# Where attention values get their gate: once into the weight matrix, or at each eviction from PSUM, on another engine

**Profile.** One profiled execution on the slowest core, in us unless ns is written; L12 is line 12 of the kernel. 1 busy time (PEld: TensorE's weight loads), 2 busy tenths in 40 slices (PEclk: granted clock), 3 DMA queues, 4 the chain that ended last, 5 costly groups with the idle time before them and its releaser, 6 DMA issues.

```text
span 468.1 us, 11406 instructions
## 1 busy us (share of the span) xinstructions
PE 402.4 (86%) x2670; PEld 317.6 (68%) x2670; DVE 357.3 (76%) x1182; ACT 293.8 (63%) x762; POOL 253.2 (54%) x342
## 2 busy tenths in 40 slices
PE   2979974099999998579999999889989699999966
PEld 2657852099999998235655666556655458999966
DVE  5738896246666666797999999999996655999954
ACT  2467761045555554366788887888865824999951
POOL 4012777215555555324555676766666690677772
PEclk9999995579999999799999999999999999999997
DMA  8911237778887772242120323000000132333327
GB/s 236 292 37 31 76 81 167 125 183 272 255 243 226 218 201 83 50 117 58 31 69 3 80 59 83 17 6 26 13 11 24 46 105 57 95 96 97 87 67 234
DMA packets 60802, 49.79 MB, mean 106 GB/s; under 512 B 18124, under 2 KB 49933, under 8 KB 60738
## 3 DMA queue, kind: packets, MB, share of 16 engines
q1 hardware_dynamic: 52338, 36.96, 30.5%
q0 software_dynamic: 5056, 8.48, 5.5%
q10 hardware_dynamic: 3344, 3.62, 2.9%
HBM read 37.25 MB, written 13.73 MB: 109 GB/s over the span
## 4 chain that ended last, share of the span: by engine, by line
PE 51%; DVE 24%; issue 11%; ACT 4%; POOL 4%; DMA 4%; SPq 1%; DVEq 0%; ACTq 0%; POOLq 0%
PE bank L1872 9%; PE bank L1851 9%; PE bank L1906 5%; DVE qk_sums L1453 3%; PE bank L1965 3%; DVE sums L1476 3%; DVE work L1490 2%; DVE big L1446 2%; PE bank L2005 2%; POOL sorted_tokens L841 2%; PE bank L1843 2%; PE bank L1929 2%; DVE work L1446 2%; PE bank L1860 2%; PE bank L1862 2%
## 5 line engine op out<-in xcount | busy, mean ns | idle before, releaser
L856 POOL DMA_INDIRECT results<-work x94 | 92.6, 985 | 84.4 <-DVE work L1399 55.6
L1906 PE MATMUL bank<-late,work 128*128 128x512 f32 x192 | 93.7, 618 | 3.1 <-DVE work L1446 1.8
L1029 ACT ACTIVATE work<-bank,mcol 128x128 f32<-128x128 f32 x94 | 43.0, 457 | 38.4 <-PE bank L1843 37.1
L1906 PEld LDWEIGHTS bank<-late,work 128*128 128x128 f32 x192 | 33.9, 196 | 33.6 <-issue 29.6
L1851 PE MATMUL bank<-work,big 128*128 128x128 f32 x376 | 51.4, 281 | 0.0
L1872 PE MATMUL bank<-big,work 128*128 x376 | 50.6, 278 | 0.1
L1851 PEld LDWEIGHTS bank<-work,big 128*128 128x128 f32 x376 | 47.6, 198 | 0.0
L1385 DVE TENSOR_SCALAR work<-bank,b_columns 128x128 f32<-128x128 f32 x94 | 28.7, 347 | 23.8 <-PE bank L1851 23.8
L1872 PEld LDWEIGHTS bank<-big,work 128*128 128x128 f32 x376 | 46.6, 195 | 0.3 <-issue 0.3
L1038 ACT ACTIVATE work<-bank,b_columns 128x128 f32<-128x128 f32 x94 | 29.5, 363 | 27.5 <-PE bank L1851 27.5
L841 POOL DMA_INDIRECT sorted_tokens<-late,router_at x32 | 31.2, 974 | 19.3 <-DVE late L1326 9.8
(11 more groups left out here) (267 smaller groups left out, 1073.5 us busy)
## 6 DMA issues: line engine op xcount, KB each, us to landing
big<-in_W SPq DMA_DIRECT2D x47, 256.0 KB, 3.4
work<-sorted_tokens SPq DMA_DIRECT2D x94, 65.0 KB, 2.9
big<-results SPq DMA_DIRECT2D x14, 256.0 KB, 3.0
big<-in_w SPq DMA_DIRECT2D x48, 56.0 KB
sorted_tokens<-zeros SPq DMA_DIRECT2D x26, 65.0 KB
big<-in_w SPq DMA_DIRECT2D x48, 32.0 KB
results<-work POOLq DMA_INDIRECT x94, 3.0
xres<-in_x SPq DMA_DIRECT2D x4, 256.0 KB, 5.2
```

Of the source, the lines that this page charges most:

```text
L856: pool.indirect_dma_start(ys[l], bass.IndirectOffsetOnAxis(xg[b][:, D:D + 1].bitcast(I32), 0), yo[b], None, bounds_check=TOPK * T - 1, oob ...
L1029: act.activation(xgT[b % 2], bank[:, ends[b % 2], 0:P], ACT.Identity, bias=scale_shift[0], scale=scale_shift[1]).then_inc(e_xTc, 1)
L1906: last = pe.matmul(bank[:, 2 * k + i, :], h3T[b], Wqkvb[:, k * HD + i * 512:k * HD + (i + 1) * 512], start=True, stop=True)
```

**Old kernel.**

- the profiled execution's own time: 469.82 us
- its span: 468.1 us
- TensorE (PE) busy: 402.4 us, 86% of the span
- DVE busy: 357.3 us, 76%
- ACT busy: 293.8 us, 63%
- POOL busy: 253.2 us, 54%

**Reference program.**

```python
ga = (2 * (ga >= 0) - 1) * jnp.maximum(jnp.abs(ga), 0.25)      # 128 gates, from L0_c and L0_wmod; gb likewise
h = _layernorm(x, axis=-1) * (1 + ca) + sa
# x + ga * attention(h): q = h WQ, k = h WK, v = h WV
score = q @ k.T / sqrt(128)
score = score * band            # 64 wide band; outside it the score is 0, not -inf
x = x + ga * (softmax(score) @ v)
h = _layernorm(x, axis=-1) * (1 + cb) + sb
x = x + gb * top2_of_16_experts(h)      # layer 0
# layer 1: a delta-rule attention, then 16 other experts and a shared one, with gates of its own
```

**Patch.**

`WV` is no longer scaled. DVE evicts the values and the extra rows in place of ACT, and multiplies by the gate while it does. The memsets of the extra rows' last column now count into the semaphore `a_wr`, so its numbers move. The columns of layer 1 and `gate_vectors(2, 1, 4)` go from behind the slot table to step 16 of DVE's loop.

```diff
-            def values(g):                      # ACT
-                act.wait_ge(a_vp, g + 1)
-                act.copy(V[:, 4 * g:4 * (g + 1), 0:D],
-                         bank[:, (4, 5, 7, 7)[g], :].rearrange("p (i n) -> p i n", i=4)).then_inc(a_v, 1)
...
-            def outside_rows(g):
...
-                act.activation(ends_of[g // 2][2 * BAND:2 * BAND + 1, 4 * (g % 2):4 * (g % 2) + 4, 0:D],
-                               bank[2 * BAND:2 * BAND + 1, (6, 7, 2, 2)[g], :].rearrange("p (i n) -> p i n", i=4),
-                               ACT.Copy, scale=-1.0).then_inc(a_wr, 1)
...
+            def values(g):                      # DVE
+                dve.wait_ge(a_vp, g + 1)
+                dve.tensor_tensor(V[:, 4 * g:4 * (g + 1), 0:D],
+                                  bank[:, (4, 5, 7, 7)[g], :].rearrange("p (i n) -> p i n", i=4),
+                                  gB[:, 0, 0, :].unsqueeze(1).to_broadcast([P, 4, D]), ALU.mult).then_inc(a_v, 1)
+
+            def last_values():
+                dve.wait_ge(a_vp, NT // 4 + 1)
+                dve.tensor_tensor(V[0:2 * BAND, NT, 0:D], bank[0:2 * BAND, 2, 0:D],
+                                  gB[0:2 * BAND, 0, 0, :], ALU.mult).then_inc(a_v, 1)
...
             gate_vectors(6, 0, 1)
-            dve.wait_ge(ld_attn, 48)
-            dve.tensor_tensor(Wa[:, 2, :], Wa[:, 2, :], gB[:, 0, 0, :], ALU.mult).then_inc(s_mod_used, 1)
...
+            def outside_rows(g):
+
+                half = g // 2
+                dve.wait_ge(a_w, g + 1)
+                if g % 2 == 0:
+                    dve.wait_ge(a_tail, 3)
+                    dve.memset(ends_of[half][2 * BAND:2 * BAND + 1, :, D:D + 1], float(T - WIN)).then_inc(a_wr, 1)
+                dve.scalar_tensor_tensor(ends_of[half][2 * BAND:2 * BAND + 1, 4 * (g % 2):4 * (g % 2) + 4, 0:D],
+                                         bank[2 * BAND:2 * BAND + 1, (6, 7, 2, 2)[g], :].rearrange("p (i n) -> p i n", i=4),
+                                         -1.0, gB[2 * BAND:2 * BAND + 1, 0, 0, :].unsqueeze(1).to_broadcast([1, 4, D]),
+                                         ALU.mult, ALU.mult).then_inc(a_wr, 1)
 
             def beside(s):
                 if s == 0:
                     window_sums()
-                    keys_outside(0)
-                elif s == 9:
-                    keys_outside(1)
+                    values(0)
+                elif s == 1:
+                    values(1)
+                elif s in (2, 3, 8, 14):
+                    outside_rows({2: 0, 3: 1, 8: 2, 14: 3}[s])
+                elif s in (5, 6):
+                    values(s - 3)
+                elif s == 12:
+                    last_values()
+                elif s == 16:
+                    dve.wait_ge(s_mod, 3)
+                    columns(1)
+                    gate_vectors(2, 1, 4)
...
             count_real_slots(0)
-            dve.wait_ge(s_mod, 3)
-            columns(1)
-            gate_vectors(2, 1, 4)
...
             def value_group(g):
-                pe.wait_ge(s_mod_used, 2)
                 pe.wait_ge(a_h, g + 1)
```

More of the change, by code:

```diff
@@ L962, in _ @@
             hidden(3)
-            def values(g):
-                act.wait_ge(a_vp, g + 1)
-                act.copy(V[:, 4 * g:4 * (g + 1), 0:D],
-                         bank[:, (4, 5, 7, 7)[g], :].rearrange("p (i n) -> p i n", i=4)).then_inc(a_v, 1)
-            def last_values():
-                act.wait_ge(a_vp, NT // 4 + 1)
-                act.copy(V[0:2 * BAND, NT, 0:D], bank[0:2 * BAND, 2, 0:D]).then_inc(a_v, 1)
-            def outside_rows(g):
-                act.wait_ge(a_w, g + 1)
-                if g % 2 == 0:
-                    act.wait_ge(a_tail, (3, 7)[g // 2])
-                act.activation(ends_of[g // 2][2 * BAND:2 * BAND + 1, 4 * (g % 2):4 * (g % 2) + 4, 0:D],
-                               bank[2 * BAND:2 * BAND + 1, (6, 7, 2, 2)[g], :].rearrange("p (i n) -> p i n", i=4),
-                               ACT.Copy, scale=-1.0).then_inc(a_wr, 1)
-            def beside(s):
[L983 to L988, removed]
+            def beside(s):
                 if s in (4, 5, 10):
                     keys({4: 1, 5: 2, 10: 3}[s])
-                if s in (5, 6):
-                    values(s - 3)
             def queries(t, b, q):
@@ L1281, in _ @@
             dve.wait_ge(s_consts, 3)
-            def keys_outside(half):
-                dve.wait_ge(a_tail, (3, 7)[half])
-                dve.memset(ends_of[half][2 * BAND:2 * BAND + 1, :, D:D + 1], float(T - WIN))
+            def outside_rows(g):
[8 more added lines that the diff above has]
+                                         ALU.mult, ALU.mult).then_inc(a_wr, 1)
             def beside(s):
@@ L1729, in beside @@
                     key_group(1)
-                    pe.wait_ge(a_wr, 2)
+                    pe.wait_ge(a_wr, 3)
                     value_group(2)
@@ L1741, in beside @@
                 elif s == 10:
-                    pe.wait_ge(a_wr, 3)
+                    pe.wait_ge(a_wr, 5)
                     key_group(3)
@@ L1751, in beside @@
                 elif s == 16:
-                    pe.wait_ge(a_wr, 4)
+                    pe.wait_ge(a_wr, 6)
                     pe.wait_ge(ld_c1, 16)
@@ L1787, in attend @@
                     pe.wait_ge(a_v, g + 2)
-                    pe.wait_ge(a_wr, g + 1)
+                    pe.wait_ge(a_wr, g + 2 + g // 2)
                     pe.wait_ge(a_tail, (4, 5, 7, TAILS)[g])
```

**Estimate beforehand.** POOL's token scatters, fed by DVE's loop, were taken to set the end of the stage. The 2.85 us block less 0.7 us slack adds about 2.2 us, evictions and early gain cancel: 469.8 + 2.2 = 472.0 us, range 469.2 to 474.6.

**Outcome.** Slower: a run takes 1.4% more time than it did.

The changed kernel took 476.12 us (median of 4 runs, 475.44 to 477.22), the kernel before in the same rounds 469.65 us. The ratio is 1.0142, with a 95% interval of 1.0104 to 1.0180: 6.5 us lost, where 2.2 us had been forecast. Ratios leave out executions that took over 1.5% more than the fastest of the same kernel.

A forecast was written before the change was run, and what follows sets the result against it.

The forecast's parts named there:

- 2.2 us had been forecast: Whole kernel: POOL late by about 2.2 us from step 16 on, the 2.85 us block less 0.7 us of slack.
- the evictions cancel: DVE's loop and ACT: about 1 us of late evictions where DVE is full, against 1 to 1.5 us gained.
- the relief of ScalarE: Ahead of the first softmaxes: ACT no longer evicts there, where it waited 2.3 us; part of the 1 to 1.5 us.
- the early gain of 1 to 1.5 us: Early part: ACT freed ahead of the first softmaxes, value products not waiting for scaled weights; 1 to 1.5 us together.
- the block delays what stands behind it in the loop: DVE's loop, step 16: 2.85 us of columns and gate vectors put where DVE has next to no idle time.
- the 0.7 us to spare: Next pair's first scatter: router result at 64.05 us, scatter at 65.53 us, about 0.8 us needed between; about 0.7 us slack.
- the first scatter of the next pair: POOL at 65.53 us: held up through its pair's last router result, done at 64.05 us; late by about 2.2 us.
- the time moves by as much as POOL is held up: Start of the experts: first tokens wait for the last scatter, issued at 84.59 us; POOL's 2.2 us passes to the time.

**Why the prediction was wrong.**

The main cause is the block of columns and gate vectors of layer 1 (called the block below), 2.85 us of VectorE work that was moved from behind the slot table, where it held up nothing, into the loop over the tiles. With this block alone moved into the kernel before, the time was 477.25 us, ratio 1.0155; with the block alone put back in the changed kernel it was 470.82 us, ratio 1.0013 against the kernel before. The direction was forecast rightly; the size was forecast as 2.2 us and is 6.5 us, outside the range.

**Right in sum: the evictions cancel.** The prediction let the slower evictions on VectorE (estimated at 0.75 us, measured at 0.68 to 0.69 us) and the relief of ScalarE cancel each other. The changed kernel without the moved block differs from the kernel before by 0.13%, with an interval of -0.30 to +0.57%. The two halves were not measured singly. Kernels with the evictions on VectorE reached the 13th of the 32 token scatters, the last landmark ahead of what the block delays, at 59.2 to 60.8 us (4 profiles), those with them on ScalarE at 58.9 to 60.4 us (6 profiles), so the early gain of 1 to 1.5 us that the prediction counted on isn't seen.

**Right: the block delays what stands behind it in the loop.** It took 2.85 us, as its rows in the old place said, and it held up GpSimd's token scatters. From the 13th to the last of them it took 26.84 us in place of 24.16 us: 2.7 us, where 2.2 us were forecast. VectorE's next router results came 3.3 us later against the 13th scatter, not 2.85 us, since 0.55 us of idle time followed the block; less the 0.7 us to spare, that gives 2.7 us. One wait was overlooked: the prediction had the first scatter of the next pair as the one held up, for its router results. The third scatter of the pair already under way was held up first, by 2.4 us, since it waits for the band product of a later tile, with about 1.0 us to spare before.

**Wrong: "the time moves by as much as POOL is held up".** This is the step that failed. It fits the chain of waits of the kernel before, which names the last scatter's landing as what the experts' first tokens waited for (start us, length us):

```profile
84.59 5.42 DMA sorted_tokens<-late,router_at
```

But the experts' first load waits for several inputs, of which the chain names the last alone. It waits for the scatters and for the zero rows (rows of zeros that fill up each expert's part of the sorted buffer, sent once VectorE has counted the tokens of each expert), and it stands behind the slot table in SyncE's order. With GpSimd alone held up by 2.5 us in the kernel before the time didn't change (ratio 0.9998, interval 0.9959 to 1.0038): from the last scatter to the load it was 3.0 us in place of 6.0 us. The scatter went out when the DMA engines were nearly through with the zero rows and the first expert weights (busy share 0.16 from 86 to 88 us); in the kernel before these kept them busy until 88 us, over 3 us behind the last scatter (0.95 from 86 to 88 us). That the traffic sets the landing is read from these shares. The Trainium skill has a rule that this fits ("DMA: Bandwidth & Descriptors", Queues, rings and completion order): the semaphore of a transfer is written only when all earlier writes of that DMA engine, across its queues, have landed. The trace agrees as far as it shows the landing; no run here separates that rule from plain sharing of the engines.

**Missed: VectorE's slot table is late as well, and by more.** The prediction followed GpSimd alone. The copy of the expert counts, which releases zero rows and slot table, came 4.55 us later against the 13th scatter (20.26 in place of 15.71 us). 2.85 us of that is the block and 0.55 us the pause right behind it; the other 1.15 us come in the rest of the loop, which TensorE works at 1.2 GHz from about 64.6 us on, after it had stood for 3.64 us. With TensorE kept busy in that time the counts came 0.6 us sooner, so the clock is about half of the 1.15 us; the rest wasn't followed up.

**What the two together cost.** A late table alone (by 4.4 us) cost 0.4 us, late scatters alone (by 2.5 us) nothing; both intervals reach up to 1.8 us. Both at once, with VectorE's and TensorE's loop untouched, cost 4.2 us (ratio 1.0090, interval 1.0052 to 1.0128), far more than the two alone. The block, inside the loop ahead of both, makes both late at once, and by the point estimates this is the greater part of the 6.5 us. The landmarks are less clear-cut: the late table alone put off the first token load by 2.4 us, the late scatters alone not at all, and both together by 3.2 us. So the scatters had slack, the table only some 2 of its 4.4 us.

**What stays open.** About 2 us lie between the 4.2 us of the two together and the 6.5 us of the change. The two intervals overlap (1.0052 to 1.0128 and 1.0104 to 1.0180), so this rest may be no more than noise. In the changed kernel the first expert product came 3.2 us later against the 13th scatter (36.4 in place of 33.2 us); the other half of the 6.5 us lies in no landmark that was read. Keeping TensorE busy during the block won nothing back (476.17 us), so it isn't the early fall of its clock in the loop. The changed kernel's executions had a lower mean clock (0.935, mean of 14) than those of the kernel before (0.946, mean of 13), and one profile has its extra half clock in layer 1, around 352 and 378 us, nearly 300 us behind the moved block. Why that came more often wasn't found: single profiles of kernels that lost nothing have such stretches as well (with the scatters alone late, a mean of 0.94 from 340 to 400 us), and with TensorE kept busy during the block the mean clock was 0.941 (mean of 6) with the loss unchanged. Nor is it explained why 2.4 us of lateness in the first token load cost 0.4 us with the table alone late, and 3.2 us of it cost 4.2 us with both late; the interval of the first reaches 1.8 us, and each landmark is from one execution.

**What to carry to other kernels.**

Where a stage starts on the join of several chains, find every input of the join and its slack, not only the one that a profile names last: a delay of one can be free, and work put ahead of the fork, where it delays several inputs at once, can cost more than its own length (here 6.5 us for 2.85 us). Work that belongs to a later layer goes behind the last result that the stage boundary waits for, not into a loop in which its engine feeds the others, even if it is under 3 us in length. And check that the profiled execution is a typical one: here it was 3.9 us quicker than the kernel's median and seemed to confirm the forecast.

**What the runs showed of the hardware.**

A scatter's time to land depended on what else was queued: 6.0 us from the last scatter to the load that waited for it with the DMA engines full (busy share 0.95 and more until 88 us), 3.0 us with them nearly empty (0.16). The same eviction of 128x512 float32 from PSUM took 0.59 us as a copy on ScalarE and 0.68 us with a multiplication by a broadcast row on VectorE; one partition of 512 took just as long on either, 0.59 and 0.69 us. Executions of one kernel differed by 6.8 us, and TensorE's mean granted clock with them (466.99 us at 0.952, 473.77 us at 0.939), which is more than the effect under study.
